# FFN phases: the last turn takes its one tile through output projection, normalisation and gated part as two halves of two batch rows each

## The chip, the core and the metric

The kernel runs on one NeuronCore of a Trainium2 chip. Its time is the device time of one execution in microseconds (us). The engines named below are TensorE (PE; its weight loads are PEld), VectorE (DVE), ScalarE (ACT), GpSimd (POOL) and SyncE (SP, which here only issues transfers and waits).

## What is computed

The input x has 4 batch rows of 1024 tokens with 128 channels. The whole is a macaron block: a local-attention feed-forward branch of two layers, full attention with binarised weights, and the same branch again. One layer of the branch, cut to the part that the change touches, is

```
x = x + o @ wo                      # o: local attention output, 8 heads of 64
h = shift_token(x)                  # upper 64 channels come from the token before
h = (h - mean) / sqrt(var + 1e-5)   # over the 128 channels
h = h @ w1 + b1                     # 128 -> 2 * 341
a, g = split(h)
x = x + (a * gelu(g)) @ w2 + b2     # 341 -> 128
```

The branch result enters the running sum with a factor of one half. All of this is in FP32.

## The kernel before

The program is a row of phases with a barrier of all engines and a clearing of semaphores between them: a setup phase, the branch (f0), projection, attention and output of the full attention, a layer norm, and the branch again (f1), which also writes the output.

Each of the two branches is one call of `ffn_phase`. Tokens lie on the free axis, channels on the partitions. The unit of work is a tile: one block of 128 tokens of all four batch rows, so 512 columns. Eight tiles make a layer, two layers a phase, 16 tiles a phase. The order of the work is written out by hand in one function `turn(n, f, x)` for each engine: n is the tile in its attention part, f the tile behind it, in its feed-forward part, and x the tile ahead, in its projections. The three are interleaved, so that each engine finds work of another tile while one waits. At the end of a phase the pipeline runs empty: the turn before the last has no x, and the last turn has only f, tile 15. It is this last turn, once in f0 and once in f1, that the change touches.

The feed-forward part of a tile is a chain through PE, ACT and DVE, each step over all 512 columns:

- `evict_outputs` (ACT, L798) brings the turned attention output of each batch row into `oT`; that of row 3 comes last, in the turn before.
- `project_out` (PE, L608): four matmuls, summed in PSUM bank 7. `add_attention` (DVE, L953) adds the residual into `x1`.
- `shift_tokens` (ACT, L805 and L806): two copies into `h2`, one for each half of the channels.
- `centre` (PE, L614), `square_centred` (ACT, L810), `variance` (PE, L621), `deviation` (ACT, Ln at L814 and Exp at L816), `scale_centred` (DVE, L958), which leaves the normalised tile in `hn`.
- `gated` for k = 0, 1, 2 (PE, L629 and L631): an a part and a g part of 114 rows. `gelu` (ACT, L820), `gate` (DVE, L963), which leaves a product in `u`.
- `project_down` (PE, L638): three matmuls, summed. `add_gated` (DVE, L970 and L976) adds bias and residual into the stream, and in the second layer half of that into `X`.

In the last turn the three `gated` steps have banks of their own, two for each k (`alone`), so that PE doesn't wait for `gate` between them, and `project_down` starts on a chunk as soon as that chunk is gated.

In f1 the last turn has a second job, the output. `turn_back(t)` (PE, L646) transposes token block t of all four batch rows out of `X` with four transposes into one of the banks 2 to 5, and `keep_rows(t)` (DVE, L982) copies it to SBUF. Blocks 0 to 6 are ready before the last turn and are strewn among the steps of the chain; PE does none of `gated` k = 1 before all seven are copied. When they are, SP issues one transfer of 448 KB for each batch row (L1157). Block 7 needs the end of the chain, and SP then issues the last transfer of 256 KB (L1159).

A matmul of FP32 stands in the profile as two records, with a weight load for each; a transpose stands as one.

## Time and profile before

| | |
|---|---|
| median of 3 runs | 2416.65 us (2415.31 to 2418.84) |
| the profiled execution's own time | 2424.09 us |
| span of the profile, first to last instruction | 2422.3 us |
| PE busy | 2272.3 us, 94% of the span |
| DVE busy | 1804.6 us, 75% |
| ACT busy | 1503.2 us, 62% |
| granted clock of PE, mean (1 is 2.4 GHz) | 0.969 |
| last turn of f0 | from 788.8 to 815.9 us |
| last turn of f1, with the last transfer | from 2397.3 to 2422.3 us |

The profile is one execution on the chip. Times in it count from the start of the span. The granted clock has two levels, 1.00 for 2.4 GHz and 0.50 for 1.2 GHz; a value between is a stretch with both. Records of matmuls overlap, as they are pipelined: four of them that stream 512 columns each follow each other at 0.43 us but last 0.59 us each.

### The profile page before, as it was taken

Reading aid. Unit: us, or ns where it says so; the run is one execution under the profiler, and the core shown is the slowest. Engines: PE = TensorE matmul, PEld = TensorE weight load, DVE = VectorE, ACT = ScalarE, POOL = GpSimd, SP = SyncE. Lnnn points to the kernel's source line nnn. Section 1 sums busy time; section 2 is a strip of 40 time slices with the busy share of each in tenths; the row PEclk is TensorE's granted clock in tenths of the full one; section 3 lists DMA queues with packets and bytes.
Section 4 is the critical chain, followed back from the end, with each engine's and each line's share of the span. In section 5 each row is a group of like instructions: output and inputs, shape, how many; then the busy total and the mean of one; then the engine's idle time right before and its main releaser. Section 6 shows DMA issues by size and latency. Waiting matters only on the chain. (4 is left out here: it accounts for less than half of the span.)

```text
span 2422.3 us, 49222 instructions
## 1 busy us (share of the span) xinstructions
PE 2272.3 (94%) x17324; PEld 1076.9 (44%) x17324; DVE 1804.6 (75%) x2550; ACT 1503.2 (62%) x1989; POOL 768.7 (32%) x692
## 2 busy tenths in 40 slices
PE   5999999999998879999999999997999999999997
PEld 2555555555555312222222222223555555555554
DVE  4767767777775489989989899934777777777774
ACT  3566666666665416767767677775656656656654
POOL 3433334434432351112112212003444344344340
PEclk8999999999999859999989999998999999999999
DMA  5121121121120160211211211001112112112111
GB/s 142 43 49 35 39 48 35 40 49 35 39 48 14 57 138 8 52 30 38 50 31 35 46 38 36 23 1 40 43 42 47 33 42 48 34 42 47 34 40 37
DMA packets 156712, 104.53 MB, mean 43 GB/s; under 512 B 105286, under 2 KB 132208, under 8 KB 154288
## 3 DMA queue, kind: packets, MB, share of 16 engines
q1 hardware_dynamic: 122032, 72.32, 13.0%
q0 software_dynamic: 32656, 29.30, 5.6%
q10 hardware_dynamic: 1904, 1.31, 0.2%
q8 instruction: 74, 1.21, 0.2%
q14 instruction: 46, 0.38, 0.1%
HBM read 34.68 MB, written 8.65 MB: 18 GB/s over the span
## 5 line engine op out<-in xcount | busy, mean ns | idle before, releaser
L1589 DVE TENSOR_REDUCE att_neg_half<-psum 128x1 f32<-128x512 f32 x1024 | 655.1, 684 | 41.8 <-PE psum L1491 39.8
L1564 ACT ACTIVATE xs<-psum 128x1024 f32<-128x1024 f32 x512 | 496.2, 1022 | 247.7 <-PE psum L1513 245.9
L1061 POOL TENSOR_TENSOR f_rot<-f_rot 128x1024 f32<-128x1024 f32 x128 | 302.2, 2361 | 559.0 <-DVE f_rot L915 559.0
L910 DVE TENSOR_TENSOR f_rot<-psum,tab 128x1024 f32<-128x1024 f32 x128 | 156.8, 1225 | 271.0 <-ACT f_sq L757 201.2
L1073 POOL TENSOR_TENSOR f_rot<-f_rot,f_rnorm 128x1024 f32<-128x1024 f32 x128 | 243.4, 1901 | 283.9 <-ACT f_rnorm L774 283.9
L541 PE MATMUL psum<-wqkv,f_hT 128*128 128x512 f32 (+1 forms) x512 | 254.8, 622 | 32.1 <-DMA f_hT<-xs 16.7
L1513 PE MATMUL psum<-Q,K 96*128 96x512 bf16 x1024 | 273.9, 390 | 11.6 <-issue 10.9
L1524 PE MATMUL psum<-xs 128*9 128x512 f32 x2048 | 274.1, 608 | 0.6 <-ACT xs L1564 0.6
L1491 PE MATMUL psum<-Km,Qm 32*128 32x512 bf16 x704 | 167.8, 411 | 12.3 <-PEq L118 10.2
L787 ACT ACTIVATE f_rot<-f_rot 128x1024 f32<-128x1024 f32 x128 | 135.3, 1057 | 70.5 <-DVE f_rot L930 69.9
L915 DVE TENSOR_TENSOR f_rot<-psum,tab 128x512 f32<-128x512 f32 x256 | 163.7, 681 | 0.0
L963 DVE SCALAR_TENSOR_TENSOR f_u<-psum,b_all,f_u 114x512 f32<-114x512 f32 x96 | 71.8, 748 | 121.1 <-ACT f_u L820 121.1
L930 DVE TENSOR_TENSOR f_rot<-psum,f_neg_max 128x1024 f32<-128x1024 f32 x128 | 156.8, 1225 | 4.3
L541 PEld LDWEIGHTS psum<-wqkv,f_hT 128*128 128x128 f32 x512 | 94.4, 196 | 137.4 <-issue 119.0
L926 DVE TENSOR_REDUCE f_neg_max<-psum 128x8 f32<-128x1024 f32 x128 | 155.5, 1215 | 0.0
L921 DVE TENSOR_REDUCE f_ss<-f_sq 128x16 f32<-128x1024 f32 x128 | 154.7, 1209 | 0.0
L556 PEld LDWEIGHTS psum<-ident,f_rot 128*128 128x128 f32 x1024 | 120.4, 141 | 69.6 <-issue 65.6
L592 PE MATMUL psum<-f_v_mix,f_probsT 128*64 128x65 f32 x2048 | 146.8, 224 | 2.2 <-ACT f_probsT L792 2.2
L820 ACT ACTIVATE f_u<-psum,b_all 114x512 f32<-114x512 f32 x96 | 66.0, 687 | 131.4 <-PE psum L631 131.0
L592 PE MATMUL psum<-f_v_cur,f_probsT 128*64 128x65 f32 x2048 | 146.7, 224 | 0.0
L1491 PEld LDWEIGHTS psum<-Km,Qm 32*128 32x128 bf16 x704 | 37.5, 92 | 244.6 <-DVE att_neg_half L1589 227.8
L1513 PEld LDWEIGHTS psum<-Q,K 96*128 96x128 bf16 x1024 | 81.7, 99 | 138.7 <-issue 53.6
(149 smaller groups left out, 3725.4 us busy)
## 6 DMA issues: line engine op xcount, KB each, us to landing
f_v_mix<-f_v_cur SPq DMA_DIRECT2D x256, 130.0 KB, 2.3
f_qkT<-f_qkT SPq DMA_DIRECT2D x128, 128.0 KB, 2.2
Q<-qk_parts POOLq DMA_DIRECT2D x16, 576.0 KB, 2.3
K<-qk_parts POOLq DMA_DIRECT2D x48, 192.0 KB, 9.2
f_hT<-xs SPq DMA_DIRECT2D x128, 64.0 KB, 2.1
qk_parts<-parts SPq DMA_DIRECT2D x16, 256.0 KB, 4.7
Qm<-qk_parts POOLq DMA_DIRECT2D x40, 64.0 KB, 2.3
Km<-qk_parts POOLq DMA_DIRECT2D x80, 32.0 KB, 2.4
```

Source lines behind the costliest of these rows:

```text
L541: last = nc.tensor.matmul(qk_pair[:, i, :], hT[:, b, :], m.wqkv[:, bass.ds(n.l, 1), i * INNER:(i + 1) * INNER].rearrange("p a n -> p (a n) ...
L592: last = nc.tensor.matmul(pair(b)[WIN * w:WIN * (w + 1), h // 4, (h % 4) * (FD + 1):(h % 4 + 1) * (FD + 1)], probsT[b % 2][:, h, WIN * w:W ...
L910: nc.vector.tensor_tensor(rot[b][:, :].rearrange("p (q h d) -> p q h d", q=2, h=FH), qk, one, ALU.mult)
L915: last = nc.vector.tensor_tensor(dst[:, :, :, 32 * i:32 * i + 32], qk[:, :, :, 32 - 32 * i:64 - 32 * i], two[:, :, :, 32 * i:32 * i + 32], ...
L930: nc.vector.tensor_tensor(rot[b][:, :].rearrange("p (j a n) -> p a j n", j=PAIRS, a=2), pair(b).rearrange("p a (j n) -> p a j n", j=PAIRS) ...
L1061: nc.gpsimd.tensor_tensor(rot[b][:, :], rot[b][:, :], rot2[b % 2][:, :], ALU.add).then_inc(add_done, 1)
L1073: nc.gpsimd.tensor_tensor(qk, qk, rnorm[:, b, :].unsqueeze(2).broadcast_to([P, 2 * FH, FD]), ALU.mult).then_inc(k_ready, 1)
L1491: last = nc.tensor.matmul(bank[:, :], Qm[q.slot(ahead)][rows, qt * P:(qt + 1) * P], Km[q.slot(ahead)][rows, kc * 512:(kc + 1) * 512], star ...
L1513: last = nc.tensor.matmul(e_slot(e)[:, h % 2, :], K[q.slot()][:, h, kt * P:(kt + 1) * P], Q[q.slot()][:, h, qc * 512:(qc + 1) * 512], star ...
L1524: last = nc.tensor.matmul(O[32 * h:32 * h + DH + 1, :], vq[q.slot(ahead)][:, kt, h, :], probs_of(u % 2, h), start=kt == 0, stop=kt == NT - 1)
L1564: nc.scalar.activation(probs_of(u % 2, 2 * e, 2).rearrange("p (a n) -> p a n", a=2), e_slot(e), ACT.Exp, scale=float(DH) ** -0.5).then_inc ...
L1589: last = nc.vector.tensor_reduce(neg_half[:, q.slot(ahead), row, kc:kc + 1], bank[:, :], AX.X, ALU.max, negate=True)
```

## The change

In both phases the last turn has functions of its own on PE, ACT and DVE. The tile's four batch rows are split into two halves, rows 0 and 1 and rows 2 and 3, of 256 columns each, and every step from the output projection to the addition into `X` is done for half 0 and then for half 1, with semaphores that count halves. The projection, the centring and the down projection of half h go to bank 6 + h, its variance to bank h, and its gated part of chunk k to bank 2k + h, a and g side by side in one bank. PE no longer waits for the output of batch row 3 before it projects half 0; it waits for row 1 (`ot_evicted` of row 2h + 1).

The order changes with it. On PE both halves of the projection come first, then `turn_back` 0 and 1, `centre` of half 0, `turn_back` 2, `centre` of half 1, `turn_back` 3, both variances, `turn_back` 4 to 6, then the gated part; `project_down` of a half starts when all three chunks of that half are gated. On DVE `keep_rows` 0 to 3 come behind both halves of the residual addition, and 4 to 6 behind both halves of `scale_centred`. On ACT the steps go in pairs: copies of both halves, squares of both, Ln and Exp of half 0 and then of half 1, and six `gelu`. The transposes of block 7 wait for their half of `X`; `keep_rows(7)` and all the transfers are as before. The amount of arithmetic is the same.

```diff
@@ -476,8 +476,27 @@
         V_BANK = A_BANK = m.bank[6]
         G_BANK = m.bank[7]
 
-        def ag_banks(k, alone):
-            return (m.bank[2 * k], m.bank[2 * k + 1]) if alone else (A_BANK, G_BANK)
+
+        HALVES = 2
+        half_counts = ("last_wo", "last_x1", "last_h2", "last_cen", "last_csq", "last_var", "last_lv", "last_rstd",
+                       "last_hn", "last_g", "last_gelu", "last_u", "last_w2")
+        (last_wo, last_x1, last_h2, last_cen, last_csq, last_var, last_lv, last_rstd,
+         last_hn, last_g, last_gelu, last_u, last_w2) = [sem(s) for s in half_counts]
+
+        def rows_of(h):
+            return slice(2 * h, 2 * h + 2)
+
+        def tokens_of(h):
+            return slice(2 * h * P, (2 * h + 2) * P)
+
+        def mid_bank(h):
+            return m.bank[6 + h][:, 0:2 * P]
+
+        def var_bank(h):
+            return m.bank[h][:, 0:2 * P]
+
+        def half_bank(k, h, g):
+            return m.bank[2 * k + h][0:HC, g * 2 * P:(g + 1) * 2 * P]
...
             def variance(f, n):
-                if n:
-                    pe.wait_ge(v_evicted, n.cur(B - 1))
+                pe.wait_ge(v_evicted, n.cur(B - 1))
                 pe.wait_ge(csq_ready, f.now())
                 nc.tensor.matmul(A_BANK[:, :], m.mean_ones[:, :], hn[:, :], start=True, stop=True).then_inc(var_ready, 1)
 
-            def gated(f, k, alone=False):
-                a_bank, g_bank = ag_banks(k, alone)
+            def gated(f, k):
                 if k == 0:
                     pe.wait_ge(hn_ready, f.now())
-                elif not alone:
+                else:
                     pe.wait_ge(u_ready, f.chunk(k - 1))
-                nc.tensor.matmul(a_bank[0:HC, :], m.w_all[:, f.l, 512 + k * HC:512 + (k + 1) * HC],
+                nc.tensor.matmul(A_BANK[0:HC, :], m.w_all[:, f.l, 512 + k * HC:512 + (k + 1) * HC],
                                  hn[:, :], start=True, stop=True).then_inc(a_ready, 1)
-                nc.tensor.matmul(g_bank[0:HC, :], m.w_all[:, f.l, 512 + (CH + k) * HC:512 + (CH + k + 1) * HC],
+                nc.tensor.matmul(G_BANK[0:HC, :], m.w_all[:, f.l, 512 + (CH + k) * HC:512 + (CH + k + 1) * HC],
                                  hn[:, :], start=True, stop=True).then_inc(g_ready, 1)
...
@@ -647,28 +663,56 @@
                 last.then_inc(turned_back, 1)
 
             def last_turn(f):
-                pe.wait_ge(ot_evicted, f.cur(B - 2))
+                w1 = 512 + 2 * CH * HC
                 pe.wait_ge(out_done, f.it + NT)
-                turn_back(0)
-                turn_back(1)
-                project_out(f)
-                turn_back(2)
-                turn_back(3)
-                centre(f)
-                turn_back(4)
-                variance(f, None)
-                turn_back(5)
-                turn_back(6)
-                gated(f, 0, True)
-                pe.wait_ge(rows_ready, early)
-                gated(f, 1, True)
-                gated(f, 2, True)
-                project_down(f, True)
-                pe.wait_ge(x_done, 1)
-                turn_back(NT - 1)
+                pe.wait_ge(v_evicted, f.cur(B - 1))
+                for h in range(HALVES):
+                    pe.wait_ge(ot_evicted, f.cur(2 * h + 1))
+                    for k in range(4):
+                        last = nc.tensor.matmul(mid_bank(h), m.w_all[:, f.l, k * P:(k + 1) * P],
+                                                oT[:, k, rows_of(h), :].rearrange("p b t -> p (b t)"), start=k == 0, stop=k == 3)
+                    last.then_inc(last_wo, 1)
+                if out is not None:
+                    turn_back(0)
+                    turn_back(1)
+                for h in range(HALVES):
+                    pe.wait_ge(last_h2, h + 1)
+                    nc.tensor.matmul(mid_bank(h), m.centre[:, :], h2[:, rows_of(h), :].rearrange("p b t -> p (b t)"),
+                                     start=True, stop=True).then_inc(last_cen, 1)
+                    if out is not None:
+                        turn_back(2 + h)
+                for h in range(HALVES):
+                    pe.wait_ge(last_csq, h + 1)
+                    nc.tensor.matmul(var_bank(h), m.mean_ones[:, :], hn[:, tokens_of(h)], start=True, stop=True).then_inc(last_var, 1)
+                if out is not None:
+                    for t in range(4, early):
+                        turn_back(t)
+                for k in range(CH):
+                    if out is not None and k == 1:
+                        pe.wait_ge(rows_ready, early)
+                    for h in range(HALVES):
+                        if k == 0:
+                            pe.wait_ge(last_hn, h + 1)
+                        for g in range(2):
+                            o = 512 + (g * CH + k) * HC
+                            last = nc.tensor.matmul(half_bank(k, h, g), m.w_all[:, f.l, o:o + HC], hn[:, tokens_of(h)],
+                                                    start=True, stop=True)
+                        last.then_inc(last_g, 1)
+                for h in range(HALVES):
+                    pe.wait_ge(last_u, (CH - 1) * HALVES + h + 1)
+                    for k in range(CH):
+                        last = nc.tensor.matmul(mid_bank(h), m.w_all[0:HC, f.l, w1 + k * P:w1 + (k + 1) * P],
+                                                u[:, k, tokens_of(h)], start=k == 0, stop=k == CH - 1)
+                    last.then_inc(last_w2, 1)
+                if out is not None:
+                    t = NT - 1
+                    for b in range(B):
+                        pe.wait_ge(x_done, b // 2 + 1)
+                        last = nc.tensor.transpose(row_bank(t)[:, b * P:(b + 1) * P], m.X[:, (b * NT + t) * P:(b * NT + t + 1) * P], m.ident[:, :])
+                    last.then_inc(turned_back, 1)
 
             def turn(n, f, x):
-                if out is not None and n is None and x is None:
+                if n is None and x is None:
                     last_turn(f)
                     return
                 if n:
...
+            def last_turn(f):
+                nc.scalar.preload_act_table_set("natural_log_exp_and_others")
+                act.wait_ge(cen_ready, f.before())
+                for h in range(HALVES):
+                    act.wait_ge(last_x1, h + 1)
+                    nc.scalar.activation(h2[0:64, rows_of(h), :], x1[0:64, rows_of(h), 1:P + 1], ACT.Copy)
+                    nc.scalar.activation(h2[64:128, rows_of(h), :], x1[64:128, rows_of(h), 0:P], ACT.Copy).then_inc(last_h2, 1)
+                for h in range(HALVES):
+                    act.wait_ge(last_cen, h + 1)
+                    nc.scalar.activation(hn[:, tokens_of(h)], mid_bank(h), ACT.Square).then_inc(last_csq, 1)
+                for h in range(HALVES):
+                    act.wait_ge(last_var, h + 1)
+                    nc.scalar.activation(hn[:, tokens_of(h)], var_bank(h), ACT.Ln, bias=m.eps[:, :]).then_inc(last_lv, 1)
+                    act.wait_ge(last_lv, h + 1)
+                    nc.scalar.activation(hn[:, tokens_of(h)], hn[:, tokens_of(h)], ACT.Exp, scale=-0.5).then_inc(last_rstd, 1)
+                for k in range(CH):
+                    for h in range(HALVES):
+                        act.wait_ge(last_g, k * HALVES + h + 1)
+                        nc.scalar.activation(u[:, k, tokens_of(h)], half_bank(k, h, 1), ACT.Gelu,
+                                             bias=m.b1_all[:, f.l, CH + k:CH + k + 1]).then_inc(last_gelu, 1)
+
             def turn(n, f, x):
+                if n is None and x is None:
+                    last_turn(f)
+                    return
...
-                    last = nc.vector.scalar_tensor_tensor(x, x_out, 0.5, x, ALU.mult, ALU.add)
-                    if isinstance(f.t, int) and f.t == NT - 1:
-                        last.then_inc(x_done, 1)
+                    nc.vector.scalar_tensor_tensor(x, x_out, 0.5, x, ALU.mult, ALU.add)
...
             def last_turn(f):
-                keep_rows(0)
-                keep_rows(1)
-                add_attention(f)
-                keep_rows(2)
-                keep_rows(3)
-                keep_rows(4)
-                keep_rows(5)
-                scale_centred(f)
-                keep_rows(6)
+                at = slice(f.t * P + 1, (f.t + 1) * P + 1)
+                dve.wait_ge(x1_zero, 1)
+                dve.wait_ge(out_done, f.it + NT)
+                dve.wait_ge(h2_staged, f.before())
+                nc.vector.tensor_copy(x1[:, :, 0:1], x1[:, :, P:P + 1]).then_inc(x1_before, 1)
+                for h in range(HALVES):
+                    dve.wait_ge(last_wo, h + 1)
+                    dve.wait_ge(x1_before, f.it + 1)
+                    nc.vector.tensor_tensor(x1[:, rows_of(h), 1:P + 1], mid_bank(h).rearrange("p (b t) -> p b t", b=2),
+                                            m.xs[:, f.l, rows_of(h), at], ALU.add).then_inc(last_x1, 1)
+                if out is not None:
+                    for t in range(4):
+                        keep_rows(t)
+                for h in range(HALVES):
+                    dve.wait_ge(last_rstd, h + 1)
+                    nc.vector.tensor_tensor(hn[:, tokens_of(h)], mid_bank(h), hn[:, tokens_of(h)], ALU.mult).then_inc(last_hn, 1)
+                if out is not None:
+                    for t in range(4, early):
+                        keep_rows(t)
                 for k in range(CH):
-                    gate(f, k, True)
-                add_gated(f)
-                keep_rows(NT - 1)
+                    for h in range(HALVES):
+                        dve.wait_ge(last_gelu, k * HALVES + h + 1)
+                        nc.vector.scalar_tensor_tensor(u[:, k, tokens_of(h)], half_bank(k, h, 0), m.b1_all[:, f.l, k:k + 1],
+                                                       u[:, k, tokens_of(h)], ALU.add, ALU.mult).then_inc(last_u, 1)
+                for h in range(HALVES):
+                    x_out = m.xs[:, 1 - f.l, rows_of(h), at]
+                    x = m.X[:, :].rearrange("p (b t) -> p b t", b=B)[:, rows_of(h), f.t * P:(f.t + 1) * P]
+                    dve.wait_ge(last_w2, h + 1)
+                    nc.vector.scalar_tensor_tensor(x_out, mid_bank(h).rearrange("p (b t) -> p b t", b=2), m.b2_all[:, f.l:f.l + 1],
+                                                   x1[:, rows_of(h), 1:P + 1], ALU.add, ALU.add).then_inc(out_done, 1)
+                    dve.wait_ge(out_done, f.it + NT + h + 1)
+                    nc.vector.scalar_tensor_tensor(x, x_out, 0.5, x, ALU.mult, ALU.add).then_inc(x_done, 1)
+                if out is not None:
+                    keep_rows(NT - 1)
 
             def turn(n, f, x):
-                if out is not None and n is None and x is None:
+                if n is None and x is None:
                     last_turn(f)
                     return
```

The hunks left out take the argument `alone` away from `gated`, `gelu`, `gate` and `project_down`, which now serve the other turns only, and call them without it.

## Rows read from the trace of the kernel before

**Rows 1.** The page: span, busy time of the engines, and the granted clock in 40 slices.

```profile
span 2422.3 us, 49222 instructions
...
PE 2272.3 (94%) x17324; PEld 1076.9 (44%) x17324; DVE 1804.6 (75%) x2550; ACT 1503.2 (62%) x1989; POOL 768.7 (32%) x692
...
PEclk8999999999999859999989999998999999999999
```

**Rows 2.** The chain that ended last, last turn of f1: start us, us, engine, tile, line.

```profile
2396.64 0.87 PE psum L646 x8
2397.51 3.53 PE psum L608 x8
...
2401.14 0.70 DVE f_x L953
...
2402.50 0.64 ACT f_h L806
...
2403.18 1.14 PE psum L614 x2
...
2404.34 0.61 ACT f_hn L810
...
2406.16 0.70 ACT f_hn L814
...
2406.88 0.64 ACT f_hn L816
...
2408.29 1.11 PE psum L629 x2
...
2413.69 2.77 PE psum L638 x6
...
2416.56 0.76 DVE xs L970
...
2417.42 0.70 DVE X L976
...
2418.86 0.69 DVE xs L982
```

**Rows 3.** Timeline of ACT, last turn of f1; in brackets idle time before and its releaser.

```profile
2396.68 0.60 ACT L798 ACTIVATE f_oT<-psum 128x512 f32<-128x512 f32 x1 [2.94 <-PE psum L601]
...
2407.53 1.28 ACT L820 ACT_TABLE_LOAD   x1
```

**Rows 4.** Timeline of TensorE, last turn of f0, and of the matmuls of 128 columns behind it.

```profile
788.82 6.47 PE L608 MATMUL psum<-f_oT,w_all 128*128 128x512 f32 x8 [0.69 <-ACT f_oT L798]
797.44 1.72 PE L614 MATMUL psum<-f_h,centre 128*128 128x512 f32 x2 [2.15 <-ACT f_h L806]
...
804.08 2.05 PE L629 MATMUL psum<-f_hn,w_all 128*114 128x512 f32 x2 [2.16 <-DVE f_hn L958]
...
831.30 1.05 PE L1263 MATMUL psum<-att_w,xs 128*128 128x128 f32 x8
```

**Rows 5.** Timeline of ACT in the last turn of f0.

```profile
788.17 0.60 ACT L798 ACTIVATE f_oT<-psum 128x512 f32<-128x512 f32 x1 [3.14 <-PE psum L601]
```

**Rows 6.** Timeline of DVE in the last turn of f0.

```profile
815.18 0.69 DVE L976 SCALAR_TENSOR_TENSOR X<-xs,X 128x512 f32<-128x512 f32 x1
```

**Rows 7.** Windows: length, busy us of each engine (x instructions), granted clock (PEclk), DMA share.

```profile
787.30:794.30 7.00, 6.31 (x11) 2.82 (x12) 0.00 (x0) 1.88 (x2) 0.00 (x0) 0.52 0.00 0
797.90:808.00 10.10, 7.25 (x9) 2.20 (x8) 0.69 (x1) 3.32 (x5) 0.00 (x0) 0.50 0.00 0
2395.00:2418.00 23.00, 17.64 (x62) 8.81 (x62) 10.40 (x17) 8.39 (x11) 0.00 (x0) 1.00 0.28 80
```

**Rows 8.** Groups by line and form: busy us, mean ns, idle time before.

```profile
L930 DVE TENSOR_TENSOR f_rot<-psum,f_neg_max 128x1024 f32<-128x1024 f32 x128 | 156.8, 1225 | 4.3
...
L792 ACT ACTIVATE f_probsT<-psum 128x1024 f32<-128x1024 f32 x128 | 131.8, 1029 | 14.7 <-PE psum L581 14.7
...
L608 PEld LDWEIGHTS psum<-f_oT,w_all 128*128 128x128 f32 x256 | 47.2, 195 | 48.7 <-issue 47.6 <-ACT f_oT L798 1.1
```

More of the change, by code:

```diff
@@ L617, in variance, with project_down @@
             def variance(f, n):
[L618 to L619 removed]
+                pe.wait_ge(v_evicted, n.cur(B - 1))
                 pe.wait_ge(csq_ready, f.now())
                 nc.tensor.matmul(A_BANK[:, :], m.mean_ones[:, :], hn[:, :], start=True, stop=True).then_inc(var_ready, 1)
[L623 to L624 removed]
+            def gated(f, k):
                 if k == 0:
                     pe.wait_ge(hn_ready, f.now())
[L627 removed]
+                else:
                     pe.wait_ge(u_ready, f.chunk(k - 1))
[L629 removed]
+                nc.tensor.matmul(A_BANK[0:HC, :], m.w_all[:, f.l, 512 + k * HC:512 + (k + 1) * HC],
                                  hn[:, :], start=True, stop=True).then_inc(a_ready, 1)
[L631 removed]
+                nc.tensor.matmul(G_BANK[0:HC, :], m.w_all[:, f.l, 512 + (CH + k) * HC:512 + (CH + k + 1) * HC],
                                  hn[:, :], start=True, stop=True).then_inc(g_ready, 1)
[L634 removed]
+            def project_down(f):
+                pe.wait_ge(u_ready, f.chunk(CH - 1))
                 for k in range(CH):
[L636 to L637 removed]
                     last = nc.tensor.matmul(G_BANK[:, :], m.w_all[0:HC, f.l, 512 + 2 * CH * HC + k * P:512 + 2 * CH * HC + (k + 1) * P],
@@ L706, in turn @@
                         pe.wait_ge(v_evicted, x.cur(0))
-                    gated(f, 0, n is None)
+                    gated(f, 0)
                 if x:
@@ L714, in turn @@
                 if f:
-                    gated(f, 1, n is None)
+                    gated(f, 1)
                 if n:
@@ L719, in turn @@
                 if f:
-                    gated(f, 2, n is None)
+                    gated(f, 2)
                 if n:
@@ L727, in turn @@
                 if f:
-                    project_down(f, n is None)
+                    project_down(f)
                 if x:
@@ L816, in deviation, with gelu @@
                 nc.scalar.activation(hn[:, :], hn[:, :], ACT.Exp, scale=-0.5).then_inc(rstd_ready, 1)
-            def gelu(f, k, alone=False):
+            def gelu(f, k):
                 act.wait_ge(g_ready, f.chunk(k))
-                nc.scalar.activation(u[:, k, :], ag_banks(k, alone)[1][0:HC, :], ACT.Gelu,
+                nc.scalar.activation(u[:, k, :], G_BANK[0:HC, :], ACT.Gelu,
                                      bias=m.b1_all[:, f.l, CH + k:CH + k + 1]).then_inc(gelu_done, 1)
+            def last_turn(f):
[18 more added lines that the diff above has]
+                                             bias=m.b1_all[:, f.l, CH + k:CH + k + 1]).then_inc(last_gelu, 1)
             def turn(n, f, x):
+                if n is None and x is None:
+                    last_turn(f)
+                    return
                 if not n:
@@ L854, in turn @@
                 if f:
-                    gelu(f, 0, n is None)
+                    gelu(f, 0)
                 if x:
@@ L862, in turn @@
                 if f:
-                    gelu(f, 1, n is None)
-                    gelu(f, 2, n is None)
+                    gelu(f, 1)
+                    gelu(f, 2)
                 if n:
@@ L958, in scale_centred, with gate @@
                 nc.vector.tensor_tensor(hn[:, :], G_BANK[:, :], hn[:, :], ALU.mult).then_inc(hn_ready, 1)
-            def gate(f, k, alone=False):
+            def gate(f, k):
                 dve.wait_ge(a_ready, f.chunk(k))
                 dve.wait_ge(gelu_done, f.chunk(k))
-                nc.vector.scalar_tensor_tensor(u[:, k, :], ag_banks(k, alone)[0][0:HC, :], m.b1_all[:, f.l, k:k + 1], u[:, k, :],
+                nc.vector.scalar_tensor_tensor(u[:, k, :], A_BANK[0:HC, :], m.b1_all[:, f.l, k:k + 1], u[:, k, :],
                                                ALU.add, ALU.mult).then_inc(u_ready, 1)
@@ L1021, in turn @@
                 if f:
-                    gate(f, 0, n is None)
+                    gate(f, 0)
                 if x:
@@ L1025, in turn @@
                 if f:
-                    gate(f, 1, n is None)
+                    gate(f, 1)
                 if x:
@@ L1032, in turn @@
                 if f:
-                    gate(f, 2, n is None)
+                    gate(f, 2)
                 if x:
```

3 lines of the change are left out of this document (removed).

## The prediction

> **What bounds the kernel now.** I read the page first. PE is busy for 2272 of 2422.3 us [rows 1], but that says little here: the change touches two short stretches, the last turn of f0 and the last turn of f1, some 27 us and 25 us. So the second view is the chain that ended last, cut to the last turn of f1 [rows 2]. What the reader is to see is that it walks through PE, DVE and ACT in turn, one 512-column operation each, with 0.02 to 0.10 us between them and no other wait: each engine idles while the next one works. Only the projection (3.5 us), the gated part (2408.29 to 2413.69, 5.4 us) and the down projection (2.8 us) keep PE busy by themselves. The transposes of the output (L646 x8 at 2396.64) lie in the gaps, except that two of them stand ahead of the projection, which would have started no earlier anyway: ACT has row 3 of `oT` only at 2396.68 + 0.60 = 2397.28 [rows 3]. Third, the same turn in f0. From the eviction of row 3 (788.17 + 0.60 = 788.77, [rows 5]) to the end of `X` (815.18 + 0.69 = 815.87, [rows 6]) it takes 27.10 us; in f1 it takes 2418.12 - 2397.28 = 20.84 us for the same work and more. Why is in the fourth view, windows with the granted clock [rows 7]: f0's turn ran at 0.52 from 787.3 to 794.3 and at 0.50 from 797.9 to 808.0, f1's at 1.00 throughout. Its matmuls show it: the projection took 6.47 us in f0 against 3.5, the centring 1.72 against 1.14 [rows 2, 4]. So f0 loses 6.3 us to the clock.
>
> **What the halves cost.** No row has 256 columns in these operations, so the price is bounded. PE: a record of 512 columns takes its 0.43 us (3.53 us for eight), eight of 128 columns took 1.05 us with the loads and the end in it [rows 4], eight transposes 0.87 us [rows 2]; so the time goes with the columns and a half record streams in 0.21 us. DVE: 1225 ns for 1024 columns [rows 8] against 0.70 for 512 gives 0.27 us for 256 columns, so a half takes 0.42 (0.49 where the whole takes 0.76). ACT: 1029 ns [rows 8] against 0.61 gives 0.21 us for 256 columns: halves take 0.39, Ln 0.48, Exp and the copies 0.42, `gelu` about 0.48. The other bound is that a DVE or ACT half costs what a whole does; I take the slope, as 512 against 1024 columns is the next pair of sizes, and keep the other end.
>
> **The sum at full clock, f0.** Times count from the end of the eviction of row 3. Before: projection ends at 3.8, gated begins at 11.0 (2408.29), down ends at 19.2 (2416.46), `X` ends at 20.8.
>
> Projection: PE is free 0.64 us before zero (the 0.69 us of idle time in rows 4) and half 0 needs no row 3. Half 0 ends at 1.4, half 1 at 3.1. Gain 0.7 us.
>
> Statistics: `x1` of half 0 is done at 1.9 and its copies at 2.7, all under half 1's projection. For half 1: `x1` at 3.6, two copies until 4.4, centring 4.5 to 5.2, square 5.6, variance until 6.3. ACT runs in order, so half 0's square waits for half 1's copies (4.4 to 4.8); its variance ends at 5.6, Ln and Exp at 6.6, `scale_centred` at 7.0. Gated starts at 7.05; half 1's `hn` is there at 7.9, as half 0's first chunk ends streaming. From the end of the projection that is 4.0 us against 7.2: gain 3.3.
>
> Gated and down: 24 half records of 0.21, 5.1 us, without a stall, to 12.2. The last `gelu` and `gate` of half 0 end at 12.6, so PE waits 0.4 us, then both down projections (2.6 us) to 15.3. Before, down could begin on chunks 0 and 1 while chunk 2 was gated; now a half waits for all its chunks. 8.3 us against 8.2: loss 0.1. The table load of 1.28 us ahead of the first `gelu` [rows 3] follows half 1's Exp (7.5) and ends at 8.8; the first `gelu` is 0.6 us late and PE, with its own banks for every chunk, waits for none of it.
>
> End: the two DVE operations on half 1 alone, 1.1 us against 1.65. Gain 0.6. In all 0.7 + 3.3 - 0.1 + 0.6 = 4.5 us, rounded to 4.4. With whole prices on DVE and ACT the same schedule ends at 19.1: gain 1.7.
>
> **The sum, f1.** Projection as above, gain 0.7. Six times, though, a transpose block now stands in PE's order before something of the chain: 0 and 1 (0.87 us) before the centring of half 0, 2 and 3 around that of half 1, 4 to 6 (1.3 us) before gated. Centring of half 1 then ends at 5.3, both variances at 6.6, Exp of half 1 at 8.0, the blocks at 7.75, so gated starts at 7.8 instead of 11.0: gain 2.5 here. DVE has `keep_rows` 4 to 6 behind half 1's `scale_centred` (8.5), three copies of 0.69, started each 0.65 apart, until 10.5. PE has done chunk 0 by 9.5 and must wait for all seven blocks before chunk 1: a new stall of 1.0 us. Behind that wait stand all the other gated matmuls and both down projections, and the gates of chunk 0 stand behind the copies on DVE, which costs nothing more, as PE waits for no gate. Down ends at 17.05 (9.25 us for this part against 8.2: loss 1.1). End: two transposes instead of four remain after `X`, and with the half operations the last transfer is issued at 19.4 instead of 22.3 (2418.86 + 0.69 in rows 2, and the issue): gain 0.8 in this part. In all 0.7 + 2.5 - 1.1 + 0.8 = 2.9 us. The large transfers start at 10.5 instead of 11.6 and still end ahead of the last one, so that one's time stays. With whole prices on DVE and ACT this is about 0.
>
> **The clock in f0.** The fall at about 787.5 comes before this turn's first matmul, from work that is unchanged. The clock came back at about 794.4, 5.6 us into the projection, and the second time at about 808.1, 4.0 us into the gated part (804.08) [rows 4, 7]. Now PE goes on without the pause at 788.1, so I put the first return 4.0 to 6.3 us after 788.1, at 792.1 to 794.4. Work at 1.2 GHz takes twice its time, so 2.0 to 3.1 us are lost; I take 2.3. Then the clock fell again at about 797.9, after a pause of 2.15 us before the centring [rows 4], and gated began at half. The new pauses in the middle are 1.1 us and 0.7 us, and f1 went through its own pauses at 1.00 [rows 7]. I take no second fall. Of the 6.3 us then 2.3 remain: gain 4.0. If the clock falls again, a gated part that starts at 1.2 GHz costs 2 to 3.4 us more (2.0 for the 4.0 us at half of before).
>
> In that sum the profiled execution goes from 2422.3 by 4.4 + 2.9 + 4.0 = 11.3 us to 2411.0. Its own time is 2424.09, 1.8 us above its span; the median of the runs is 2416.65, 7.4 us below. Part of that may be clock that those runs didn't lose, so for them I take 2.7 us of clock and not 4.0: 10.0 us in all, 2406.65, rounded to 2407. Everything in the other turns is taken as unchanged.
>
> **A rule on transposes.** In rows 2 and 7 the transposes fill f1's gaps and the clock stays at 1.00, while f0 without them falls. The Trainium skill, "TensorE: Matmul & The Clock Gate", Part 4, says that work in transpose mode does not count as PE activity in the same way. By that rule f1 should have fallen as f0 did; the trace speaks against it. If it did hold, f1 before would have had the same losses as f0 and a gain of some 4 us more to give; the row decides.
>
> **Rivals.** *The clock takes its part back*: it falls again in f0's middle, or in f1 at the new stall before chunk 1. For it: at these places PE works only 1.3 of 3.6 us in f0. Against: shorter pauses than before. It gives 4.5 to 8 us, 2409 to 2412.
>
> *The halves cost nearly what wholes do*: on DVE and ACT the gains at full clock fall from 7.3 to about 2, with the clock's part 2412 to 2415. The slope between 512 and 1024 columns speaks against it. *Weight loads show*: the change has 60 records and 60 loads a turn where there were 30. A load lasts 195 ns [rows 8], a half record streams 0.21 us. If the 28 or so additional loads lay bare they would cost 5.5 us a turn, 11 in both, and the time would stay at 2417 to 2418. Against it: eight records of 128 columns took 1.05 us, which is 8 x 0.107 and one load. The Trainium skill, in Part 3 of the same page, says that a weight load overlaps running matmuls only when it goes to another group of rows. By that rule all these full-height loads would lie bare; rows 4 say they do not.
>
> *Slower*: PE stays at 1.2 GHz through both last turns, because no step is long enough to bring the clock back. The work on PE's path (12.0 us in f0, 14.6 us in f1) then costs itself once more: f0 28.4 instead of 27.1, f1 +11.7, some 2429. It would turn the result to slower by 0.2% only from 14.8 us of PE work at 1.2 GHz more than I forecast, so it needs both turns. Against it: the projection and the gated part are unbroken stretches like those after which the clock came back at 794.4 and 808.
>
> *It does little*: the timed runs lose less in f0 than the profiled one, and the halves wait for each other in order; gain under 4.8 us.
>
> **The numbers.** 0.2% of this time is 4.8 us, about what a measurement of this kernel can tell from no change. Forecast: 0.60, its own range 2403.5 to 2409. Clock takes back: 0.22. Nearly whole prices, bare loads and little effect: 0.14 together. Slower: 0.04. The first two give faster by over 0.2% except at the edge of the second (0.02), the third mostly not (0.01 of it does): faster 0.81, same 0.15, slower 0.04. The range takes the forecast and the second case, with the scatter of 1 us or so of a median of three runs: 2402.5 to 2412.5.
>
> **What would show it.** In the profile after: in both last turns the first L608-like record begins as soon as the transposes of row 3's output are done; first gated matmul near 7 us (f0) and 8 us (f1) after the eviction of row 3; a stall of about 1 us on PE in f1 before chunk 1, released by a copy of `keep_rows`; gated and down as long as before; f1's last transfer issued some 3 us earlier after the eviction; half operations of 0.39 to 0.49 us; and f0's middle at 1.00. I am wrong if half operations last over 0.6 us, if half records follow each other at more than 0.3 us at full clock, or if the gated part runs at 0.50 in either turn.

## The result, and the profile after

The changed kernel takes 2401.05 us (2399.82 to 2402.28, 5 runs) against 2416.65 us (2414.31 to 2425.77, 5 runs): ratio 0.9929, 95% interval 0.9916 to 0.9942, so 15.6 us less. Forecast were 10 us, 2407, with 2402.5 as the lower end of the range. The direction was right, the size was not.

The page of the changed kernel, which answers to [rows 1]: PE's busy time fell by 14 us, with 60 matmul records more, because fewer of them ran at 1.2 GHz: the mean granted clock is 0.976 against 0.969.

```profile
span 2399.8 us, 49362 instructions
...
PE 2258.2 (94%) x17384; PEld 1086.2 (45%) x17384; DVE 1806.7 (75%) x2564; ACT 1506.5 (63%) x2005; POOL 768.7 (32%) x692
...
PEclk8999999999999959999999999998999999999999
```

The profiled executions differ by more than the medians (2422.3 against 2399.8 us of span; before's own time was 2424.09, 7.4 above its median), so the two traces are compared stretch by stretch. Each number is a difference of two times in rows like those below.

| stretch | before | after |
|---|---|---|
| start to eviction of row 3 in f0 | 788.77 | 786.32 |
| **f0's last turn, to the end of `X`** | 27.10 | 17.48 |
| end of `X` in f0 to eviction of row 3 in f1 | 1581.41 | 1573.14 |
| **f1's last turn, to the issue of the last transfer** | 22.30 | 20.13 |
| that to the end of the span | 2.68 | 2.69 |

The two turns give 9.6 + 2.2 = 11.8 us. The forecast for the profiled execution was 8.4 + 2.9 = 11.3. The rest of the 22.5 us lies in code that did not change. The experiments below show that some of it can be chance and some of it cannot.

f0's last turn. TensorE's timeline after, for [rows 4]:

```profile
785.48 4.83 PE L672 MATMUL psum<-f_oT,w_all 128*128 128x256 f32 x16
...
791.70 0.70 PE L680 MATMUL psum<-f_h,centre 128*128 128x256 f32 x2 [0.96 <-ACT f_h L873]
...
794.30 5.43 PE L698 MATMUL psum<-f_hn,w_all 128*114 128x256 f32 x24 [0.73 <-DVE f_hn L1066]
799.96 2.86 PE L704 MATMUL psum<-f_u,w_all 114*128 114x256 f32 x12 [0.22 <-DVE f_u L1073]
```

ACT, for [rows 5], and DVE, for [rows 6]:

```profile
785.72 0.60 ACT L842 ACTIVATE f_oT<-psum 128x512 f32<-128x512 f32 x1 [3.40 <-PE psum L620]
...
789.57 0.41 ACT L873 ACTIVATE f_h<-f_x 64x256 f32<-64x256 f32 x1
...
793.38 0.42 ACT L881 ACTIVATE f_hn<-f_hn 128x256 f32<-128x256 f32 x1
```

```profile
788.62 0.42 DVE L1059 TENSOR_TENSOR f_x<-psum,xs 128x256 f32<-128x256 f32 x1 [4.03 <-PE psum L672]
...
803.38 0.42 DVE L1082 SCALAR_TENSOR_TENSOR X<-xs,X 128x256 f32<-128x256 f32 x1
```

The projection (L672, 16 half records) starts at 785.48, ahead of the eviction of row 3, which ends at 786.32. The gated part starts at 794.30, 8.0 us after it (before: 15.3), its 24 half records take 5.43 us, `X` ends at 803.80. The halves cost what the slope said: 0.42 us on DVE, 0.41 for a copy and 0.42 for Exp on ACT. Two windows of the changed kernel with the granted clock, for [rows 7]:

```profile
784.60:787.80 3.20, 3.20 (x10) 2.75 (x11) 0.00 (x0) 1.88 (x2) 0.00 (x0) 0.50 0.00 0
788.00:803.80 15.80, 12.87 (x55) 9.28 (x53) 6.34 (x14) 8.15 (x17) 0.00 (x0) 1.00 0.01 2
```

It fell at 784.5, in the turn before, was back at 787.9, and stayed at 1.00 through the turn, where before it was at 0.50 for 10.1 us of the middle.

f1's last turn, the chain that ended last, for [rows 2], and then TensorE's timeline around the new stall:

```profile
2376.30 4.62 PE psum L672 x16
2380.93 0.87 PE psum L662 x8
2381.80 0.43 PE psum L680 x2
...
2383.54 0.45 PE psum L686 x2
...
2386.20 1.80 DVE xs L1048 x3
...
2388.05 2.86 PE psum L698 x12
...
2391.98 2.87 PE psum L704 x12
...
2394.88 0.49 DVE xs L1079
...
2396.36 0.69 DVE xs L1048
```

```profile
2385.55 1.89 PE L698 MATMUL psum<-f_hn,w_all 128*114 128x256 f32 x8
2388.05 3.71 PE L698 MATMUL psum<-f_hn,w_all 128*114 128x256 f32 x16 [0.61 <-DVE xs L1048]
```

The steps of the sum are all there: the transposes (L662) stand in the chain ahead of the centring (L680), and 1.80 us of copies (L1048) hold chunk 1 of the gated part. PE finished chunk 0 at 2385.55 + 1.89 = 2387.44 and went on at 2388.05: a stall of 0.6 us, forecast 1.0. The projection ran at 1.2 GHz for its first half, as the clock had fallen 1.0 us ahead of it in this execution, and ended 4.0 us after the eviction instead of 3.1.

### The profile page after: what moved, and what is told of

The parts are those of the page before. It is cut to its first block and busy times, and to the rows that moved or that the text cites. A ratio compares the mean times of both kernels' runs of the same rounds, so it can differ in the third digit from the quotient of the medians.

```text
span 2399.8 us, 49362 instructions
## 1 busy us (share of the span) xinstructions
PE 2258.2 (94%) x17384; PEld 1086.2 (45%) x17384; DVE 1806.7 (75%) x2564; ACT 1506.5 (63%) x2005; POOL 768.7 (32%) x692
## 5 line engine op out<-in xcount | busy, mean ns | idle before, releaser
L560 PE MATMUL psum<-wqkv,f_hT 128*128 128x512 f32 (+1 forms) x512 | 252.4, 616 | 32.7 <-DMA f_hT<-xs 16.7
L567 PE MATMUL psum<-wqkv,f_hT 128*128 128x512 f32 (+1 forms) x256 | 142.0, 636 | 0.0
```

Source lines behind the costliest of these rows:

```text
L560: last = nc.tensor.matmul(qk_pair[:, i, :], hT[:, b, :], m.wqkv[:, bass.ds(n.l, 1), i * INNER:(i + 1) * INNER].rearrange("p a n -> p (a n) ...
```

## The experiments

All ratios are to the kernel before on the same chip, with the 95% interval. Turn lengths are measured as in the table. "Next phase" is the time from the end of `X` in f0 to the first maximum of the attention phase.

| kernel | ratio | f0's turn | next phase | f1's turn |
|---|---|---|---|---|
| before (first profile) | | 27.1 | 52.6 | 22.3 |
| changed (first profile) | 0.9929 (0.9916 to 0.9942) | 17.5 | 50.7 | 20.1 |
| e1 before again | 0.9999 (0.9988 to 1.0010) | 27.0 | 52.6 | 22.3 |
| e2 changed again | 0.9938 (0.9923 to 0.9953) | 17.4 | 50.8 | 20.1 |
| e3 halves in f0 only | 0.9957 (0.9942 to 0.9972) | 16.3 | 50.9 | 23.7 |
| e4 halves in f1 only | 0.9982 (0.9971 to 0.9993) | 26.0 | 52.0 | 19.0 |
| e5 before, f0's turn filled | 0.9981 (0.9967 to 0.9994) | 20.8 | 54.0 | 23.8 |
| e6 changed, filled and split wait | 0.9973 (0.9960 to 0.9985) | 16.3 | 50.9 | 18.4 |
| e7 before, two writes behind f0 | 1.0014 (1.0000 to 1.0028) | 26.8 | 55.6 | 22.3 |
| e8 changed, two writes behind f0 | 0.9958 (0.9942 to 0.9973) | 17.4 | 57.1 | 20.3 |
| e9 halves up to the scaling only | 0.9962 (0.9950 to 0.9975) | 17.5 | 53.9 | 19.5 |
| e10 halves from the gated part only | 1.0001 (0.9991 to 1.0011) | 25.9 | 52.5 | 23.0 |
| e11 changed, f1 filled and split wait | 0.9938 (0.9922 to 0.9953) | 17.5 | 51.2 | 18.4 |
| e12 changed, code moved | 0.9996 (0.9984 to 1.0009) | 16.3 | 52.8 | 20.4 |
| e13 changed again | 0.9938 (0.9925 to 0.9951) | 17.7 | 51.0 | 19.0 |
| e14 changed, one write behind f0 | 0.9968 (0.9957 to 0.9980) | 17.6 | 54.8 | 20.0 |
| e15 changed, two writes | 0.9962 (0.9949 to 0.9975) | 16.3 | 55.4 | 19.0 |
| e16 changed, three writes | 0.9967 (0.9955 to 0.9979) | 17.4 | 57.3 | 19.0 |

**Each phase by itself, and the spread.** e1 and e2 run the two kernels unchanged. e3 and e4 keep both forms of the last turn and choose by phase:

```diff
             def turn(n, f, x):
+                if n is None and x is None and out is None:      # e4: out is not None
+                    halves_turn(f)
+                    return
```

> The kernel before, unchanged, timed against itself. Theory A (the gain of 15.6 us is made in the two last turns and by TensorE's clock, whose falls move from one execution to the next): the ratio is 1.000 within 0.2%, the single times differ by several us, and in this profile the time from the start to the last turn of f0 and between the two last turns differs from the first profile of before by up to 8 us. Theory B (the kernel before has a fixed loss outside the last turns that the change removes): those two stretches are within 1 us of the first profile's 788.8 us and 1581.4 us.

> The changed kernel, unchanged. Theory A: 0.9935 of before within 0.0015, its last turn of f0 again 16.4 to 18.5 us (17.5 in the first profile) and that of f1 19 to 21 us (20.1 to the issue of the last transfer). Theory B: the stretch between the two last turns again near 1573.1 us, 8 us below before's, in every execution.

> The halves in f0's last turn alone; f1's last turn as before. Theory A: 8 to 12 us faster than before (0.995 to 0.9965), the last turn of f0 at about 17.5 us where it was 27.1, that of f1 at 22.3. Theory B: the time outside the turns falls too, and the gain is 12 us or more.

> The halves in f1's last turn alone; f0's last turn as before. Theory A: 2 to 3 us faster than before (0.999), the last turn of f1 20 us where it was 22.3, with PE waiting 0.6 to 1 us for the copies of blocks 4 to 6; e3 and e4 add up to the gain of both. Theory B: the two do not add up; together they are 4 us or more short of it.

The effects add within their intervals: 0.0043 + 0.0018 is 14.7 us, and the whole change is worth 15 to 17. e1's 12 runs of one unchanged kernel go from 2413.1 to 2423.6 us. Their mean granted clocks go with them: 0.972 at 2413.1, 0.969 at 2423.6. So some 10 us of difference between two profiles of before can be chance, and before's two profiles (own times 2424.1 and 2421.8) both lie 5 to 7 us above the medians of their runs. But its last turn is 27.0 us in both, and 25.9 to 26.8 in e4, e7 and e10: the loss in f0's turn is not chance. e3, whose clock did not fall ahead of the turn, shows the sum at full clock: 16.3 us, forecast 16.4. e4's turn in f1 is 19.0, the forecast 19.4. TensorE's timeline of e3's gated part, and DVE's end of `X`:

```profile
796.61 5.44 PE L724 MATMUL psum<-f_hn,w_all 128*114 128x256 f32 x24 [0.73 <-DVE f_hn L1114]
```

```profile
805.68 0.42 DVE L1130 SCALAR_TENSOR_TENSOR X<-xs,X 128x256 f32<-128x256 f32 x1
```

The stretch between the turns, from the end of `X` in f0 to the eviction of row 3 in f1, is not chance alone. It is 1573.1, 1573.1 and 1573.4 us in the first profile, e2 and e13 of the changed kernel, against 1581.4 and 1578.4 us in before's two. This is what theory B of e2 had said of the changed kernel; that before repeats its 1581.4 within 1 us, as theory B of e1 had it, did not come. Some 2 us of it lie in the next phase, treated below. The others lie between the first maximum of the attention phase and the eviction in f1: 1522.3 to 1522.5 us in those three, 1528.8 and 1525.8 us in before's two. That part does not go with the halves alone: e4 and e10 have 1529.5 and 1528.3 us there, but e5 and e7, with f0's turn in whole steps, 1525.0 and 1521.7 us. Its cause stays open.

**The clock by itself.** e5 is the kernel before with 28 transposes, read by nobody, in f0's last turn:

```diff
+                alone = n is None and x is None
+                if alone:
+                    pe.wait_ge(out_done, f.it + NT)
+                    fill(8, 5)
                 if f:
                     project_out(f)
+                if alone:
+                    fill(8, 5)
...
+                if alone:
+                    fill(4, 5)     # behind centre; fill(8, 5) behind variance
```

> The kernel before, with 28 transposes whose results nobody reads put into f0's last turn where f1 has those of the output. No halves. Theory A (the clock makes most of f0's gain): the granted clock is 1.00 for most of the turn and it takes 21 to 24 us where it was 27.1 in three profiles, so 3 to 6 us faster than before although more work is done, and 1.8 us more if the fall in the next phase goes away too. Theory C (the loss lies in the chain's latency and the clock is a bystander): the turn stays at 26 us or more and the time does not fall.

Windows of e5, with the granted clock: the last turn of f0, and two stretches of the next phase.

```profile
787.10:808.00 20.90, 16.39 (x53) 7.56 (x51) 5.08 (x7) 7.84 (x11) 0.00 (x0) 1.00 0.00 1
808.80:812.00 3.20, 3.20 (x4) 1.34 (x5) 1.76 (x1) 1.75 (x2) 3.20 (x2) 0.50 0.42 88
815.70:818.90 3.20, 3.20 (x5) 1.14 (x5) 0.00 (x0) 0.60 (x1) 1.74 (x1) 0.50 0.00 0
```

The clock stays at 1.00 and the turn takes 20.8 us, as f1's does (20.84): of before's 27.0, 6.2 us are the clock's, and the chain's own length is 20.8. But the run is only 4.6 us faster. In the next phase the clock fell twice, and its length rose from 52.6 to 54.0; and f1's turn took 23.8 us instead of 22.3, as the clock fell at 2385.7, before its eviction of row 3 had ended at 2387.0.

**Which steps pay.** e9 keeps `gated`, `gelu`, `gate`, `project_down` and the end in one piece, e10 everything ahead of them:

```diff
-                for k in range(CH):       # e9, PE; ACT and DVE likewise
-                    ...
+                gated(f, 0, True)
...
+                project_down(f, True)
```

> Only projection, residual, shift, centring, variance and scaling in halves; gated part, down projection and end in one piece of 512 columns as before. Theory A (the gain of the chain comes from the normalisation steps, not from the gated part): f0's turn 17.8 us at full clock (gated starts 3 us earlier than before, the rest as before) and at most 19 with a fall ahead of it, f1's 19.8 to 20.3 us; 0.9945 to 0.996 of before. Theory D (the gated part in halves is what pays, as the change's name has it): f0's turn stays above 24 us and f1's above 21.5.

> The reverse: everything up to the scaling in one piece as before, gated part, down projection and end in halves. Theory A: the chain gains only its end, 0.5 us in f0 and 0.7 us in f1 (21.6 us), and the clock falls in f0's turn as before, which stays at 25.5 to 26.6 us; 0.999 of before. Theory D: f0's turn below 20 us.

The first record of e9's gated part, and e10's whole one, in f0 on TensorE's timeline:

```profile
794.04 1.11 PE L650 MATMUL psum<-f_hn,w_all 128*114 128x512 f32 x2 [1.54 <-DVE f_hn L1095]
```

```profile
800.91 7.02 PE L716 MATMUL psum<-f_hn,w_all 128*114 128x256 f32 x24 [2.16 <-DVE f_hn L1039]
```

e9's gated part begins 7.6 us after its eviction of row 3 (at 786.4), e10's 14.8 us after (786.1). e9 has most of the gain, 9 of some 15 us, and a turn of 17.5 us as forecast; two falls of the clock in its next phase (53.9) are part of what it lacks. e10's 24 half records took 7.02 us where the changed kernel took 5.43, as the clock was down until 804.2; the kernel is not faster. By itself the gated part in halves gains nothing that can be told here. Behind the halved normalisation it is worth something: e9's turn of 17.5 us ran at 1.00 throughout, and so did e3's of 16.3. So the gated part, the down projection and the end in halves give 1.1 us, of which 0.8 are the gated part's start on half 0 (6.8 us after the eviction against 7.6).

**A repair that lost.** e6 puts 24 unread transposes into PE's pauses in the turn before the last of each phase, and splits f1's wait; e11 does both in f1 alone; e12 has neither, but 24 such transposes at the start of f0:

```diff
-                    if out is not None and k == 1:
-                        pe.wait_ge(rows_ready, early)
+                    if out is not None and k >= 1:
+                        pe.wait_ge(rows_ready, early - 1 if k == 1 else early)
...
+                before_last = n is not None and x is None     # e11: and out is not None
+                if before_last:
+                    fill(8, 0)      # behind turn_outputs(n, 2), turn_probs(n, 3), outputs(n, 3)
...
+            if out is None:         # e12 alone, ahead of all turns
+                fill(24, 5)
```

> The changed kernel with two additions. In the turn before the last of each phase 24 transposes that nobody reads go into PE's pauses; and in f1 PE waits for six copied blocks before chunk 1 of the gated part and for the seventh only before chunk 2. Theory A: no fall of the clock ahead of the last turns, f0's turn 16.4 us instead of 17.5, f1's 18.9 minus 0.6, about 18.4 us to the issue of the last transfer instead of 20.1; 2 to 4 us faster than the changed kernel (0.9925 of before). Theory C: the filled pauses change nothing and the gain is the 0.6 us of the split wait.

> The changed kernel with the filled pauses and the split wait of e6 in f1 alone, so behind the attention phase in PE's code. Theory F (e6 lost what it gained because 24 more transposes ahead of the attention loop moved its code, and PE then waits 2.6 us longer at each of its three jumps back): the three waits are 3.3 to 3.9 us again, the attention stretch 714 to 717 us, and the kernel is 0.5 to 2 us faster than the changed one. Theory G (the transposes themselves, by the clock they leave behind, lengthened attention): no prediction for this run but the same turns.

> The changed kernel with 24 transposes that nobody reads at the very start of f0 on PE, 760 us ahead of the last turn; the last two turns unchanged. Theory F: PE waits 6.1 to 6.5 us at each of the three jumps back in attention as in e6, and the kernel is 7 to 10 us slower than the changed one (0.997 of before). Theory G: the waits stay 3.3 to 3.9 us and the kernel is within 3 us of the changed one.

e6's turns came out as expected, 16.3 and 18.4 us, and it was slower than the changed kernel. Its attention phase took 725.4 us from the first maximum to the last, against 715.7. PE's waits at the first of the attention loop's three jumps back, in the changed kernel, in e6 and in e12 (engine, line, waited for, us in total, times, longest):

```profile
PE psum L1600 <- issue: 3.7, 1, 3.7
```

```profile
PE psum L1611 <- issue: 6.4, 1, 6.4
```

```profile
PE psum L1606 <- issue: 6.0, 1, 6.0
```

In the changed kernel, in before and in e11 all these waits are 3.3 to 3.9 us; in e6 and e12, whose common point is 24 transposes ahead of the loop in PE's code of the changed kernel, they are 6.0 to 6.5, three times. But the number of transposes ahead of the loop does not decide it: e5 has 28 of them in f0, on top of the kernel before, and its three waits are 3.9, 3.9 and 3.4 us. The first of them:

```profile
PE psum L1527 <- issue: 3.9, 1, 3.9
```

That PE waits there for its own instructions, and that it depends on where they lie, is argued, not shown: the wait is "issue", no engine or transfer releases it. e12 missed its expectation. It was to be 7 to 10 us slower than the changed kernel, and its median is 14.9 us above e11's on the same chip (2414.5 against 2399.6). The waits account for 8 us of that, the transposes themselves for an estimated 2.6 (24 at the 0.107 us that eight of them in 0.87 us give), the next phase for 1.7; the rest is open. In e11 the split wait and the filled pauses do their work in f1, whose gated part ran as one group without the stall:

```profile
2384.21 5.61 PE L702 MATMUL psum<-f_hn,w_all 128*114 128x256 f32 x24
```

f1's turn fell to 18.4 us, but e11's ratio, 0.9938, is that of the changed kernel on other chips (0.9929, 0.9938, 0.9938). It is not shown to be faster.

**When the next phase starts.** e7 and e8 put two writes of 1024 columns on DVE behind f0's last turn, e14 and e16 one and three, e15 is e8 again on e13's chip:

```diff
             turns(dve, turn, before_layer, ...)
+            if out is None:
+                for i in range(2):
+                    nc.vector.memset(rot[i][:, :], 0.0)
```

> The kernel before, with two writes of 1024 columns that nobody reads on DVE behind f0's last turn, some 1.8 us more before the next phase starts. Theory A1 (the falls of the clock behind f0's turn depend on how that turn ends, as the three profiles with the old turn show a fall in the projection phase and 78 to 85 us at 1.2 GHz in attention, and the three with the halves show none and 72 to 75): the stretch from the last turn of f0 to that of f1 changes by other than 1.8 us, between 4 us less and 2 us more. Theory A2 (the difference downstream is chance): that stretch is 1578 to 1583 us, 1.8 us more than the mean of before.

> The changed kernel with the same 1.8 us of writes behind f0's last turn. Theory A1: what the halves gain downstream depends on when the next phase starts, so the delay costs more than its 1.8 us, 3 to 8 us, with a fall in the projection phase or more time at 1.2 GHz in attention. Theory A2: it costs 1.8 us, 0.9943 of before.

> The changed kernel on the chip and in the call of the delayed ones, as their base. Theory A1: 0.993 to 0.994 of before, no fall of the clock between f0's last turn and the attention phase. Theory A2: the same time.

> The changed kernel with one write of 1024 columns on DVE behind f0's last turn, 1.1 us. Theory A1 (part of the gain lies behind f0's turn and hangs on when the next phase starts): its cost is not 1.1 us but 0 or 3 us and more, with a fall in the projection phase where it costs more. Theory A2: 1.1 us more than the changed kernel.

> The same with two writes, 2.1 us, which cost some 6 us on another chip. Theory A1: again 4 to 8 us more than the changed kernel, and the clock falls in the projection phase. Theory A2: 2.1 us.

> The same with three writes, 3.2 us. Theory A1: costs no more than two writes, as it would if only the moment of the start counted, or about 3.2 us with no fall of the clock. Theory A2: 3.2 us, in line with one and two writes.

On one chip, the medians are 2401.95 us with no write, 2409.86 with one, 2408.11 with two and 2407.61 with three. A write is 1.07 us: it lasts 0.91, with 0.16 idle ahead of it. So the first costs 7.9 us, and the next two nothing more. TensorE's timeline of the projection phase, e13 and then e14:

```profile
808.37 1.96 PE L1328 MATMUL psum<-X,centre 128*128 128x512 f32 x4 [1.74 <-PEq L118]
...
813.57 1.13 PE L1328 MATMUL psum<-X,centre 128*128 128x512 f32 x2 [2.17 <-DVE xs L1391]
```

```profile
807.36 3.42 PE L1331 MATMUL psum<-X,centre 128*128 128x512 f32 x4 [2.79 <-PEq L118]
...
813.81 2.07 PE L1331 MATMUL psum<-X,centre 128*128 128x512 f32 x2 [2.17 <-DVE xs L1394]
```

The same four records (L1328 in the one is L1331 in the other) take 1.96 us in e13 and 3.42 in e14, the next two 1.13 and 2.07: the clock was at 1.2 GHz, and fell twice. In the 20 us behind f0's turn no profile of the changed kernel has a fall (first, e2, e13), nor have e3, e6 and e11; the four with a delay have one or two; before, e1, e4, e7, e10 and e12 have one, e5 and e9 two. In the profiles of e13 and e14 the next phase accounts for 3.8 us, the write included. Another 3.2 us lie between the first maximum and the eviction in f1 (1522.4 and 1525.6), 1.1 in f1's turn, and e14 was 2.0 us ahead when f0's turn began. So where the median's other 4 us went is not settled, as single profiles scatter by as much.

What decides is not shown either. A write moves the start of the next phase, and it also lengthens PE's pause ahead of it: 1.74 us in e13, 2.79 in e14. A longer pause isn't needed, though. e12 has no write, its pauses are e13's, and the clock fell in the second of them, 5.9 us behind the end of `X`:

```profile
804.91 1.96 PE L1334 MATMUL psum<-X,centre 128*128 128x512 f32 x4 [1.74 <-PEq L118]
...
810.11 2.07 PE L1334 MATMUL psum<-X,centre 128*128 128x512 f32 x2 [2.17 <-DVE xs L1397]
```

e7 is not resolved: 3.4 us slower by the ratio, where 2.1 were added.

## Why the prediction was wrong

**What held.** The chain reading held, and the sum at full clock step by step: f0's turn 16.3 us in e3 (forecast 16.4), before's 20.8 at full clock in e5, f1's 19.0 in e4 and e13 (19.4). The gated part began 6.8 us after the eviction in e3 (forecast 7.05). Half prices, streaming records, `gelu`'s table load (gone by the time it matters), and the stall for the copies (0.6 us, forecast 1.0) are in the trace. The weight loads do not show: 24 half records in 5.43 us are 0.23 us each with the end in it, and their 24 loads last 178 ns each. The Trainium skill, "TensorE: Matmul & The Clock Gate", Part 3, says that a load overlaps running matmuls only when it goes to another group of rows. By that each of these full-height loads would wait; the trace disagrees. On transposes, e5 decides what the prediction had weighed: with 28 transposes in the turn the clock is at 1.00 throughout, where the five profiles with whole steps and none of them have 10.2 us at 0.50 in the middle. The same page's Part 4 says that transpose work does not count as PE-busy in the same way; this run disagrees.

**The step that failed: the clock's term.** The sum took 2.3 us lost in f0's turn after the change, so a gain of 4.0, and cut it to 2.7 for the timed runs, on the ground that their median lay 7.4 us under the profiled execution. The ground was false. The turn lost 5.2 to 6.3 us in all five profiles with whole normalisation steps and no filling in f0 (27.1, 27.0, 26.0 and 26.8 against 20.8, and 25.9 in e10 against an estimated 20.3, which is 20.8 less its shorter end), and what made the first profile slow lay elsewhere. After the change it lost 1.2 us, and 0 in e3, e6, e12 and e15. The term measures 5.1 us in the pair of profiles. That is 2.4 us more than forecast, and no second fall came in the middle in any of the twelve profiles with halves there.

**The step that was missing: "everything in the other turns is taken as unchanged".** The next phase got 1.9 us shorter (52.6 to 50.7), because the fall of the clock 5.9 us after f0's turn did not come. That the halves alone do not keep the fall away is shown by e14 to e16 and e12, which have them and have the fall; what decides is open. With it: 9.6 + 1.9 + 2.2 = 13.7 us. The other 1.9 of 15.6 are within the interval (3 us to either side) and not assigned; the stretch from the first maximum to f1, shorter by 3.5 and 6.3 us in the two pairs of profiles, is where they could lie.

**f1** was forecast at 2.9 us and measured 2.2 in the pair, 3.3 in e4: the difference is a fall of the clock ahead of the turn.

**The range** took the second rival, the clock taking its part back, as the wide side. It held nothing for the clock giving more, though the row of 6.3 us lost was the upper bound of that term: 4.4 + 6.3 + 2.9 gives 13.6 us, 2403, and the 1.9 us of the next phase make it 15.5.

## What to carry to other kernels

Where a chain walks through engines one large operation each, cut it into two halves so that the engines overlap; look for most of the gain in the short steps between the matmuls. The part that keeps PE busy gained nothing by itself here, and 1.1 us once it could start on the first half. If PE pauses in that stretch, price the clock apart, by the same stretch at full clock elsewhere in the trace, and take the whole loss as the bound. Treat a gain of a few us in one place with suspicion until a 1 us delay behind it has been tried.

## What the runs showed of the hardware

- One DVE write of 1.07 us behind a phase cost 7.9 us of the median, two and three no more. With each of them the clock fell behind that phase, where it had not without; one kernel without a write had the fall too.
- 24 transposes ahead of the attention loop in the changed kernel's PE code, at two places, lengthened PE's wait at each of three jumps back from 3.3 to 3.9 us to 6.0 to 6.5, 8 us in all. 28 in the kernel before did not (3.4 to 3.9).
- 28 unread transposes made a stretch of the kernel before 6.2 us shorter.
- The executions of one kernel differ by 10 us and more with the mean clock (0.972 at 2413.1 us, 0.969 at 2423.6, both e1); those of the changed kernel by 2.5 (2399.8 to 2402.3) to 5.6.
